# A recurrent layer on one core: token mixes moved into split weights, one ratio in the recurrence, three normalizations on ScalarE

## The diff under test

In the recurrent stage only:

- A projection of a mix, (n * mix + nn * (1 - mix)) @ W, becomes two projections summed in PSUM: n with the weights times mix, and nn (the same buffer, one column earlier) with the rest of the weights. The weights are split once at the start. No mix is computed any more, in the front or in the back; the feed-forward blocks and the three front projections have twice the matmuls.
- The recurrence's output uses one ratio, exp(min(u + k - pp, 60)), in place of e1 and e2: y = (aa + ratio * v) / (bb + ratio). There are three exponentials per step instead of four. The two products with v move from GpSimd to VectorE.
- x1 and X_tok are normalized on ScalarE (one activation with scale and bias per 128 x 128 tile), the nibble normalization and its sum become one VectorE operation per tile, with a scale of 1 + rstd. VectorE and GpSimd compute the small negative means and biases for it.
- The order of the parts within a step changes on VectorE, ScalarE, TensorE and GpSimd; the statistics of the next embedding, and its inverse square roots, are taken within the step before.

```diff
+                def rstd_emb(f):
+                    r, v = rs[LN_EMB], rs_ln1
+                    pool.wait_ge(var_ready[LN_EMB], f + 1)
+                    pool.tensor_tensor(r[:, :], veps[LN_EMB][:, :], exponent[:, :], ALU.pow)
...
+                    pool.tensor_tensor(nb[LN_EMB][:, :], nmean[LN_EMB][:, :], r[:, :], ALU.mult).then_inc(rstd_ready[LN_EMB], 1)
...
+                def step(f, b, e, emb_next=True):
                     if e is not None:
                         rstd(LN_ATT, e + 1)
+                        pool.tensor_tensor(nb[LN_ATT][:, :], nmean[LN_ATT][:, :], rs[LN_ATT][:, :],
+                                           ALU.mult).then_inc(rstd_ready[LN_ATT], 1)
                     if f is not None:
                         wait_apart(pool, x1_ready, f + 1, preset)
+                        pool.drain()
                         pool.tensor_copy(emb_kept, emb[:, :, :])
                         pool.drain()
-                        if gather_next:
+                        if emb_next:
+                            pool.wait_ge(nrm_ready, f + 1)
                             gather(f + 1)
-                        pool.wait_ge(exp_ready, 4 * f + 2)
-                        pool.tensor_tensor(value_in, e2b[:, :], vs[:, :], ALU.mult).then_inc(values_ready, 1)
-                        pool.wait_ge(exp_ready, 4 * f + 4)
-                        pool.tensor_tensor(value_now, e2[:, :], vs[:, :], ALU.mult).then_inc(values_ready, 1)
+                            rstd_emb(f + 1)
                         rstd(LN_X2, f + 1)
+                        pool.sem_inc(rstd_ready[LN_X2], 1)
                     if b is not None:
                         rstd(LN_NIB, b + 1)
+                        pool.tensor_tensor(nb[LN_NIB][:, :], nmean[LN_NIB][:, :], rs[LN_NIB][:, :], ALU.mult)
+                        pool.tensor_scalar(rs[LN_NIB][:, :], rs[LN_NIB][:, :], 1.0, None,
+                                           ALU.add).then_inc(rstd_ready[LN_NIB], 1)
                     if f is not None:
                         pool.tensor_tensor(emb_x2, emb_kept, x2, ALU.add).then_inc(sum_ready, 1)
...
                 dve.tensor_scalar(decay[:, :], decay[:, :], -1.0, None, ALU.mult)
+                for k, (w, mix) in enumerate(MIXED):
+                    dve.tensor_scalar(w_now[:, k, :], w[:, :], vec(mix), None, ALU.mult)
+                dve.tensor_scalar(fk_now[:, :], w_fk[:, :], vec(FMIXK), None, ALU.mult)
+                dve.drain()
+                dve.tensor_tensor(fk_prev[:, :], w_fk[:, :], fk_now[:, :], ALU.subtract)
+                for k, (w, mix) in enumerate(MIXED):
+                    last = dve.tensor_tensor(w_prev[:, k, :], w[:, :], w_now[:, k, :], ALU.subtract)
+                last.then_inc(w_ready, 1)
                 dve.drain()
...
+                    dve.tensor_scalar(nmean[n][:, :], mv[n][:, :, 0], -1.0, None, ALU.mult)
                     dve.tensor_scalar(veps[n][:, :], mv[n][:, :, 1], LN_EPS, None, ALU.add).then_inc(var_ready[n], 1)
...
                 def front_norm(f):
                     dve.wait_ge(rstd_ready[LN_EMB], f + 1)
                     ln_apply(LN_EMB, of(nrm), of(emb), rs_ln1).then_inc(nrm_ready, 1)
-                    ln_apply(LN_EMB, of(x1), of(emb), rs[LN_EMB]).then_inc(x1_ready, 1)
-                def front_mix(f):
-                    dve.wait_ge(h_ready, f + 1)
-                    dve.tensor_tensor(dif[:, :], hT[:, 1:SEQ + 1], hT[:, 0:SEQ], ALU.subtract)
-                    dve.drain()
-                    mixed(xk, dif, hT, MIXK, mix_ready)
-                    mixed(xv, dif, hT, MIXV, mix_ready)
-                    mixed(xr, dif, hT, MIXR, mix_ready)
...
                     dve.drain()
-                    dve.tensor_scalar(e1[:, :], dif[:, :], 0.0, None, ALU.max).then_inc(arg_ready, 1)
-                    dve.tensor_scalar(e2[:, :], dif[:, :], 0.0, None, ALU.min).then_inc(arg_ready, 1)
+                    dve.tensor_scalar(ratio[:, :], ratio[:, :], RATIO_MAX, None, ALU.min).then_inc(arg_ready, 1)
                 def front_wkv(f):
-                    dve.wait_ge(exp_ready, 4 * f + 2)
+                    dve.wait_ge(exp_ready, 3 * f + 2)
                     dve.tensor_tensor_scan(bb[:, 1:SEQ + 1], e1b[:, :], e2b[:, :], 0.0, ALU.mult, ALU.add)
                     dve.drain()
-                    dve.wait_ge(exp_ready, 4 * f + 4)
-                    dve.tensor_tensor(xk[:, :], e1[:, :], bb[:, 0:SEQ], ALU.mult)
-                    dve.drain()
-                    dve.tensor_tensor(xk[:, :], xk[:, :], e2[:, :], ALU.add)
-                    dve.drain()
-                    dve.reciprocal(xk[:, :], xk[:, :])
-                    dve.wait_ge(values_ready, 2 * f + 2)
-                    dve.tensor_tensor_scan(aa[:, 1:SEQ + 1], e1b[:, :], value_in, 0.0, ALU.mult, ALU.add)
-                    dve.drain()
-                    dve.tensor_tensor(xv[:, :], e1[:, :], aa[:, 0:SEQ], ALU.mult)
-                    dve.drain()
-                    dve.tensor_tensor(xv[:, :], xv[:, :], value_now, ALU.add)
+                    dve.wait_ge(exp_ready, 3 * f + 3)
+                    dve.tensor_tensor(den[:, :], bb[:, 0:SEQ], ratio[:, :], ALU.add)
+                    dve.drain()
+                    dve.reciprocal(den[:, :], den[:, :])
+                    dve.wait_ge(kv_copied, 2 * f + 2)
+                    dve.tensor_tensor(value_in[:, :], e2b[:, :], vs[:, :], ALU.mult)
+                    dve.tensor_tensor(num[:, :], ratio[:, :], vs[:, :], ALU.mult)
+                    dve.drain()
+                    dve.tensor_tensor_scan(aa[:, 1:SEQ + 1], e1b[:, :], value_in[:, :], 0.0, ALU.mult, ALU.add)
                     dve.wait_ge(gate_ready, f + 1)
-                    dve.tensor_tensor(xk[:, :], xk[:, :], gate[:, :], ALU.mult)
-                    dve.drain()
-                    dve.tensor_tensor(y[:, :], xv[:, :], xk[:, :], ALU.mult).then_inc(y_ready, 1)
+                    dve.tensor_tensor(den[:, :], den[:, :], gate[:, :], ALU.mult)
+                    dve.drain()
+                    dve.tensor_tensor(num[:, :], num[:, :], aa[:, 0:SEQ], ALU.add)
+                    dve.drain()
+                    dve.tensor_tensor(y[:, :], num[:, :], den[:, :], ALU.mult).then_inc(y_ready, 1)
...
                 def end_attention(b):
-                    h = H_tok[:, bass.ts(b, TPB), :]
                     dve.wait_ge(rstd_ready[LN_NIB], b + 1)
-                    ln_apply(LN_NIB, of(nrmB), lambda j: H_tok[:, b * TPB + j, :], rs[LN_NIB])
-                    dve.drain()
-                    dve.tensor_tensor(h, h, nrmB, ALU.add)
+                    for j in range(TPB):
+                        h = H_tok[:, b * TPB + j, :]
+                        dve.tensor_scalar(h, h, rs[LN_NIB][:, j:j + 1], nb[LN_NIB][:, j:j + 1], ALU.mult, ALU.add)
                     dve.drain()
                     ln_stats(LN_ATT, lambda j: H_tok[:, b * TPB + j, :])
...
+                def step(f, b, e, emb_next=True):
                     if f is not None:
-                        dve.wait_ge(gathered, (f + 1) * (16 * TPB))
-                        ln_stats(LN_EMB, of(emb))
+                        front_norm(f)
                     if e is not None:
                         end_attention(e)
                     if b is not None:
                         back_norm(b)
                     if f is not None:
-                        front_norm(f)
-                    if e is not None:
-                        end_out(e)
-                    if b is not None:
-                        back_mix(b)
-                    if f is not None:
-                        front_mix(f)
                         front_args(f)
                         front_wkv(f)
                     if b is not None:
                         back_gate(b)
                     if f is not None:
+                        if emb_next:
+                            emb_stats(f + 1)
                         front_out(f)
                     if b is not None:
                         back_nibble(b)
-                side_by_side(dve, step)
+                emb_stats(0)
+                step(0, None, None)
+                step(1, 0, None)
+                with dve.Fori(0, BATCH - 3) as e:
+                    step(e + 2, e + 1, e)
+                step(BATCH - 1, BATCH - 2, BATCH - 3, emb_next=False)
+                step(None, BATCH - 1, BATCH - 2)
+                step(None, None, BATCH - 1)
...
+                def normalize(n, dst, src):
+                    for j in range(TPB):
+                        last = act.activation(dst(j), src(j), ACT.Identity, bias=nb[n][:, j:j + 1], scale=rs[n][:, j:j + 1])
+                    return last
                 def step(f, b, e):
+                    if f is not None:
+                        act.wait_ge(rstd_ready[LN_EMB], f + 1)
+                        if b is not None:
+                            act.wait_ge(var_ready[LN_X2], f)
```

(124 more changed lines are left out.)

15 lines of the change are left out of this document (2 added, 13 removed).

## The program it belongs to

```python
h = take(weight, tokens)
x = layernorm(h)                       # x1
n = layernorm(x) * ln1_g + ln1_b;  nn = time_shift(n)      # one token earlier
xk, xv, xr = [n * mix + nn * (1 - mix) for mix in (mix_k, mix_v, mix_r)]
k, v, sr = xk @ Wk.T, xv @ Wv.T, sigmoid(xr @ Wr.T)
# for each token, along the sequence, w = -exp(time_decay), u = time_first
ww = u + k;       p  = max(pp, ww);  e1  = exp(pp - p);       e2  = exp(ww - p)
y  = (e1 * aa + e2 * v) / (e1 * bb + e2)
ww2 = pp + w;     p2 = max(ww2, k);  e1b = exp(ww2 - p2);     e2b = exp(k - p2)
aa, bb, pp = e1b * aa + e2b * v, e1b * bb + e2b, p2
x = x + (sr * y) @ Wo.T                # x2
n = layernorm(x) * ln2_g + ln2_b;  nn = time_shift(n)
fk, fr = [n * mix + nn * (1 - mix) for mix in (ffn_mix_k, ffn_mix_r)]
x = x + sigmoid(fr @ Fr.T) * (square(relu(fk @ Fk.T)) @ Fv.T)
h = h + x
h = h + layernorm(h)                   # the nibble layer does nothing to these inputs but pass them on
h = h + attention(layernorm(h))        # X_tok is this layernorm
h = h + mixture_of_experts(layernorm(h))
```

## Where the time went without the edit

| | before |
|---|---|
| median of 3 runs | 3614.41 us (3611.62 to 3616.3) |
| the profiled execution | 3618.43 us, span 3616.7 us |
| mean granted TensorE clock | 0.864 |
| TensorE busy | 2689.3 us, 74% |
| VectorE busy | 2480.4 us, 69% |
| ScalarE busy | 1590.7 us, 44% |
| GpSimd busy | 1303.7 us, 36% |

### One profiled run, no edit

The page is one execution under the profiler, slowest core; times in us unless marked ns, Lnnn a source line. Parts: engine busy times, 40 slices in busy tenths (PEclk is TensorE's granted clock), DMA queues, the critical chain, the costliest instruction groups (busy, mean ns, idle before and its releaser), DMA issues. The chain is left out here.

```text
span 3616.7 us, 54648 instructions
## 1 busy us (share of the span) xinstructions
PE 2689.3 (74%) x15709; PEld 1186.3 (33%) x15709; DVE 2480.4 (69%) x4649; ACT 1590.7 (44%) x2723; POOL 1303.7 (36%) x1924
## 2 busy tenths in 40 slices
PE   1554454599999999998968999999998996554352
PEld 1222222133333333333312334334333332433231
DVE  6888996677777777776628777777777772688124
ACT  1332232055555555555633555555555555332110
POOL 4443432333423332333212333433333321265563
PEclk7677677599999999999977999999999998676675
DMA  0600000100101101001000110100101100000336
GB/s 22 198 6 6 6 6 0 59 27 28 45 27 37 36 19 49 32 28 45 10 26 30 45 37 28 45 33 31 45 22 42 35 20 5 14 18 9 88 97 161
DMA packets 138036, 137.21 MB, mean 38 GB/s; under 512 B 39612, under 2 KB 104154, under 8 KB 137729
## 3 DMA queue, kind: packets, MB, share of 16 engines
q1 hardware_dynamic: 127488, 122.28, 10.6%
q0 software_dynamic: 10240, 11.25, 1.1%
HBM read 79.44 MB, written 63.05 MB: 39 GB/s over the span
## 5 line engine op out<-in xcount | busy, mean ns | idle before, releaser
L1224 ACT ACTIVATE s_pt<-s_scoreT 128x512 f32<-128x512 f32 x2048 | 1111.1, 596 | 862.9 <-PE s_scoreT L1335 715.3
L985 DVE TENSOR_REDUCE s_mg<-s_score 128x32 f32<-128x1024 f32 x1024 | 1241.8, 1223 | 357.2 <-PE s_score L1297 334.0
L1342 PE MATMUL s_psV<-s_pt,s_v_aug 128*64 128x512 f32 x4096 | 1074.2, 601 | 1.3 <-ACT s_oT L1208 0.9
L1297 PE MATMUL s_score<-s_ka,s_qa 96*64 96x512 bf16 x4096 | 652.8, 398 | 109.4 <-DVE s_mg L985 71.1
L1335 PE MATMUL s_scoreT<-s_qa,s_ka 99*64 99x512 bf16 x4096 | 651.0, 388 | 47.7 <-ACT s_pt L1224 38.6
L888 POOL TENSOR_TENSOR s_mg<-s_mg,s_mx 128x512 f32<-128x512 f32 x64 | 67.0, 1047 | 1172.0 <-DVE s_mx L992 1172.0
L1335 PEld LDWEIGHTS s_scoreT<-s_qa,s_ka 99*64 99x64 bf16 x4096 | 227.1, 110 | 627.1 <-ACT s_pt L1224 455.7
L1342 PEld LDWEIGHTS s_psV<-s_pt,s_v_aug 128*64 128x64 f32 x4096 | 293.2, 138 | 187.9 <-ACT s_oT L1208 17.9
L1297 PEld LDWEIGHTS s_score<-s_ka,s_qa 96*64 96x64 bf16 x4096 | 235.3, 112 | 353.4 <-DVE s_mg L985 135.0
L1593 POOL DMA_INDIRECT slot_x<-s_rows,s_slot_b x128 | 129.1, 1008 | 116.9 <-DVE s_slot_b L1711 77.6
L1906 POOL DMA_INDIRECT pair_y<-s_ye,s_xe x128 | 125.1, 977 | 73.3 <-issue 37.8
(11 more groups left out here) (264 smaller groups left out, 3485.5 us busy)
## 6 DMA issues: line engine op xcount, KB each, us to landing
parts_dram<-s_parts SPq DMA_DIRECT2D x32, 768.0 KB, 3.3
s_ka<-parts_dram SPq DMA_DIRECT2D x128, 96.0 KB
s_qa<-parts_dram SPq DMA_DIRECT2D x128, 96.0 KB
slot_x<-s_empty SPq DMA_DIRECT2D x16, 516.0 KB, 7.0
s_xe<-slot_x SPq DMA_DIRECT2D x32, 258.0 KB, 2.8
pair_y<-s_empty SPq DMA_DIRECT2D x16, 512.0 KB, 6.9
s_ka<-parts_dram SPq DMA_DIRECT2D x128, 64.0 KB
s_qa<-parts_dram SPq DMA_DIRECT2D x128, 64.0 KB
```

The lines of the kernel that those rows point to most:

```text
L985: dve.tensor_reduce(mg[s % 2][:, i, :], score[:, i % 2, :, :].rearrange("p b n -> p (b n)").rearrange("p (g n) -> p g n", g=GROUPS), AX.X, ...
L1224: act.activation(pt[:, h, i % 2, :], scoreT[:, h, :], ACT.Exp, scale=SCALE).then_inc(exp_done, 1)
L1297: last = pe.matmul(score[c * TILE:(c + 1) * TILE, i % 2, half, :], qa[r][0:KROWS, h, bass.ts(2 * t + c, TILE)], ka[r][0:KROWS, h, bass.ts( ...
L1342: last = pe.matmul(psV[h * VW:(h + 1) * VW, :], v_aug[p][:, t, h, :], pt[:, h, i % 2, :], start=(t == 0), stop=(t == TPB - 1))
```

## Timing with the edit

Run time went down by 3.0%.

The changed kernel takes 3503.01 us (3501.02 to 3508.54, 4 runs) beside 3615.36 us for the kernel before (3611.62 to 3633.07): ratio 0.9695, 95% interval 0.9673 to 0.9718. That is 112 us less.

A forecast was written before the change was run, and what follows sets the result against it. VectorE was taken to pace the recurrent stage, with TensorE taking over in part. Savings of 72 us and some 9 us in each of two steps, less 5, 3 and 6 us, gave about -76 us: 3538 us, range 3508 to 3575.

The forecast's parts named there:

- VectorE's savings: Recurrent stage, each full step: work taken off VectorE, less 1 us of small new operations, shortens the 72.3 us step by 19 us.
- the one ratio in the recurrence: Recurrence on VectorE: slow product and sum of about 3.1 us each become one add; about 4 us saved per step.
- The nibble normalization in one pass: Middle of the step's end part on VectorE: the added pass goes, 1.2 us saved per full step.
- From 53 us to the result: Full step of the recurrent stage: 72.3 - 19 = 53 us if nothing else takes over from VectorE.
- TensorE takes over, 53 us becoming 60: Full step: eight doubled projections add 15 us to TensorE at the fast rate; a step ends after about 60 us.
- Six full steps at 12 us saved: Recurrent stage: six full steps save 12 us each, 72 us.
- The first two steps, 18 us: Start of the recurrent stage: the first two steps save some 9 us each.
- Gathers slowed by the big memory fill beside them, 6 us lost: Recurrent stage: the gathers behind the big fill lose some 6 us.
- Splitting the weights, 3 us lost: Recurrent stage: the splitting of the weights loses 3 us.
- The drain, where the doubled blocks are exposed, 5 us lost: Drain of the recurrent stage: the doubled blocks are exposed there and lose 5 us.
- The way to a slower kernel, with TensorE at the slow rate throughout: Doubled projections cost 30 us, the chain about 85 us a step, kernel about 3690 us; chance of slower 0.05.

## Review

### Why the prediction was wrong in size and right in direction

The prediction was 3538 us, 76 us less than before, in 3508 to 3575; it came to 3503 us, 112 us less. By the traces the recurrent stage ended at 635.7 us before and at 522.9 us after, 112.8 us earlier, so all of the gain is there. A step below is the time from one reciprocal of the recurrence on VectorE to the next.

**The main cause.** The recurrent stage was paced by VectorE, which was busy for 64.7 us of a step of 72.0 us; the change takes 18.0 us of that away (46.7 us busy) and the step falls to 55.0 us. With the mixes, the normalizations of x1 and X_tok and the two-exponential form all put back on VectorE in the new order, and TensorE's projections single again, the stage ended at 594.7 us: the work taken off is worth 71.8 of the 112.8 us. The other 41 us came with the new order. In that run VectorE was busy for 65.1 us of a step of 67.4 us, no less than before, but idle for 2.3 us instead of 7.3. With all of the work off and only the embedding's statistics and their roots put back to the start of the step, the stage ended 54.2 us later: VectorE then waited 7 to 8 us in each step for the keys, since GpSimd's roots stood between the statistics and the transposes again. The two sum to more than 112.8 us, because each pays more once the other is there.

On the mean of the last six steps: 72.1 us before; 67.3 us with the new order and the old work (but the nibble normalization in one pass); 53.8 us with the work off VectorE and no second product in the projections; 55.7 us with the whole change.

**VectorE's savings: right in their sum.** About 19 us per step were expected to go; the terms as listed come to 18.9 us less 1 us for small new operations, 17.9, and 18.0 us went. Two terms behind that were not what they were taken for.

- About 4 us were expected from the one ratio in the recurrence. With the old form put back, in the new order, VectorE was busy only 0.8 us longer in a step. The two passes ahead of the reciprocal had taken 3.1 and 3.2 us because GpSimd's products ran beside them; with the products beside the reciprocal instead they took 1.2 us each. So most of these 4 us come from where the products stand.
- The nibble normalization in one pass was to save 1.2 us. Its eight operations took 3.96 us in a full step, beside a sum on GpSimd, where the two passes before took 2.13 and 1.23 us. Alone, in the drain, they took 2.14 us.

**From 53 us to the result: the order of the parts was put at nothing.** 53 us was what is left of a step when VectorE's savings alone are taken off, and 53.8 us on the mean is what the kernel without the second products took. That agreement is partly luck. The work taken off gave 13.5 us of it (67.3 to 53.8), and 4.8 us (72.1 to 67.3) came with the order, for which the prediction had no term.

**TensorE takes over, 53 us becoming 60: the step that failed.** The doubled projections were sized at 15 us on top of TensorE's chain and the net loss at 7 us per step. With the second product of every split projection left out, the last six steps took 53.8 us in place of 55.7 us on the mean, so the loss is about 2 us. Three things were missed.

- TensorE's clock rose with the work. From the kernel before to the changed one, 32 more records in a step made TensorE busy only 7.3 us longer, 34.5 to 41.7 us, while the granted clock went from 0.71 to 0.88; with the second products left out it was 0.74 to 0.81. There, behind a gap of 3.5 us, four records took 3.41 us at a granted clock of 0.56, against 1.88 us at 1.00 in a running stretch. These are its two levels, 1.2 and 2.4 GHz. The Trainium skill, "TensorE: Matmul & The Clock Gate", section "What's actually happening", says that the slow state is the default and that activity releases the throttle. The traces here agree: the busier kernel has the faster records.
- Without the doubling ScalarE's squared ReLU paces the feed-forward blocks, and the scan waits 2.5 us for the exponentials instead. The doubled products fill time that would be waited for anyway.
- The running stretch now lasts through TensorE's whole chain. The output projection, which began after a gap and took 3.76 us before, follows the feed-forward directly and takes 1.95 us; and the projections start 1.72 us apart, so that the eight added ones are 13.8 us and not 15.

Six full steps at 12 us saved were forecast, 72 us; the last six steps gained 98.1 us. This term alone misses by 26 us: of the 60 us of a step 5 us of TensorE's loss did not come, and the rest was 0.8 us longer, which gives 55.7 us.

**The first two steps, 18 us: too small.** To the first reciprocal 6.6 us were gained and in the first step behind it, with no end part and the embedding statistics already made, 17.2 us: 23.8 us.

**Gathers slowed by the big memory fill beside them, 6 us lost: did not come.** The second step, in which the gathers run beside the fill, was 55.7 us, as long as those after it, and VectorE did not wait for the embedding.

**Splitting the weights, 3 us lost: did not come.** It took VectorE from 9.8 to 12.6 us, while the first gather was still awaited.

**The drain, where the doubled blocks are exposed, 5 us lost: 9 us.** From the last reciprocal to the stage's end it went from 81.3 to 90.4 us, and with the second products left out it was 82.9 us. In the drain nothing hides TensorE. Groups of the timeline, the feed-forward of the last sequence after the change, with every second product exposed at 1.7 us:

```profile
477.54 3.65 PE L482 MATMUL s_psB<-s_hB,s_fk_now 128*128 128x512 f32 x4 [2.47 <-ACT s_hB L446]
481.02 1.88 PE L482 MATMUL s_psB<-s_hB,s_fk_prev 128*128 128x512 f32 x4
482.74 1.88 PE L482 MATMUL s_psB<-s_hB,s_fk_now 128*128 128x512 f32 x4
...
503.62 1.22 DVE L366 TENSOR_TENSOR s_rk<-s_gateB,s_psB 128x1024 f32<-128x1024 f32 x1 [30.58 <-PE s_psB L482]
```

**The way to a slower kernel, with TensorE at the slow rate throughout:** it did not happen; the clock rose.

**Which part earned what.** With the mixes alone back on VectorE and single projections the stage took 33.4 us longer, with the normalizations of x1 and X_tok alone 12.3 us, with the old form of the recurrence alone 1.7 us. The last one has two reasons: the slow passes ahead of the reciprocal did not come back in full (in five of eight steps not at all), and that work stands ahead of a wait of 4.8 us for TensorE, which takes up most of what is added. How the remaining 41 us divide between the early statistics, the rest of the order and the one-pass nibble normalization, with the old work in place, was not measured.

### What to carry to other kernels

When work moves from the engine that sets the pace to one that is half idle, price it by the gaps it fills and not by its own length: eight more projections per step, 13.8 us at their spacing of 1.72 us, cost 2 us here. Count the order too, above all a slow small operation on a third engine between two halves of a dependency; taking the embedding's statistics one step earlier was worth 54 us once the other work was off. And undo the parts both singly and together, since a common wait hides each one that is undone alone. When a part is put back in a new order, look whether its old cost came back with it: with the old form of the recurrence alone put back the slow passes stayed away in five of eight steps.

### What the runs showed of the hardware that was not expected

- A step with 121 matmul records kept TensorE busy for 41.7 us, one with 88 records for 32.4 to 33.7 us: a third more records for a quarter more time, as the granted clock was 0.88 against 0.74 to 0.81.
- Before the change VectorE's two passes ahead of the reciprocal took 3114 and 2966 ns on the mean while GpSimd multiplied tiles of the same size, and the one add in their place takes 1225 ns with no product beside it. GpSimd's first product took 4156 ns on the mean; put back on GpSimd in the new order, where it runs while VectorE is in its reciprocal, it took 2.36 us. In the kernel before, each pass ends 1.1 us after one of the products, which is about its length alone:

```profile
330.38 4.42 POOL L229 TENSOR_TENSOR s_hT<-s_e2b,s_vs 128x1024 f32<-128x1024 f32 x1 [8.90 <-ACT s_e2b L455]
334.77 3.32 POOL L231 TENSOR_TENSOR s_xr<-s_e,s_vs 128x1024 f32<-128x1024 f32 x1
...
332.78 3.11 DVE L328 TENSOR_TENSOR s_xk<-s_e,s_bb 128x1024 f32<-128x1024 f32 x1 [0.15 <-issue]
335.96 3.21 DVE L330 TENSOR_TENSOR s_xk<-s_xk,s_e 128x1024 f32<-128x1024 f32 x1
```

  The Trainium skill, "SBUF — State Buffer", section "SBUF: two separate sides", tells of a port pair that VectorE's operations with two inputs in SBUF and GpSimd's share, held by one of them for its whole instruction; these durations agree with that.
- A 128 x 128 normalization takes 480 ns on ScalarE (eight in 3.19 us) and 343 ns on VectorE (eight in 2.14 us). ScalarE's eight run ahead of hB and the exponentials, and in the kernel without the second products those became the next wait.
